# A Mamba stage: more products with B on GpSimd, the Silu of the gate in its own unit, the last product with C on VectorE

**Profiler page.** One profiled execution on the slowest core, in us unless ns is written; L12 is line 12 of the kernel. 1 busy time (PEld: TensorE's weight loads), 2 busy tenths in 40 slices (PEclk: granted clock), 3 DMA queues, 4 the chain that ended last, 5 costly groups with the idle time before them and its releaser, 6 DMA issues. The chain is left out here.

```text
span 1946.7 us, 26915 instructions
## 1 busy us (share of the span) xinstructions
PE 1765.5 (91%) x9655; PEld 1384.4 (71%) x9655; DVE 1449.5 (74%) x2228; ACT 1065.2 (55%) x1856; POOL 1038.8 (53%) x625
## 2 busy tenths in 40 slices
PE   6888989898988889766799999999999899999999
PEld 2555566665656566555688888888888688888888
DVE  4899999999999999999766656665344765555555
ACT  5875767777686776777433333333433433333433
POOL 2898899989899898988721111112445311111111
PEclk9999999999999999998999999999999999999999
DMA  6223223322323223252000000000000000000000
GB/s 186 87 83 99 90 89 92 97 89 89 98 85 95 90 91 92 88 178 70 1 1 1 0 0 1 1 22 6 1 1 0 1 11 11 11 11 11 8 13 14
DMA packets 57363, 97.97 MB, mean 50 GB/s; under 512 B 10928, under 2 KB 11056, under 8 KB 57136
## 3 DMA queue, kind: packets, MB, share of 16 engines
q1 hardware_dynamic: 57264, 96.74, 15.7%
HBM read 92.00 MB, written 4.72 MB: 50 GB/s over the span
## 5 line engine op out<-in xcount | busy, mean ns | idle before, releaser
L380 POOL TENSOR_TENSOR m_U<-m_U,m_C 128x1024 f32<-128x1024 f32 x256 | 603.6, 2367 | 58.6 <-DVE m_U L878 48.2
L517 PEld LDWEIGHTS m_y<-ident,m_U 128*128 128x128 f32 x2048 | 248.5, 146 | 116.7 <-issue 74.1
L878 DVE TENSOR_TENSOR_SCAN m_U<-m_dA,m_carry,m_U 128x512 f32<-128x512 f32 x256 | 311.9, 1264 | 7.1 <-ACT m_dA L749 6.6
L878 DVE TENSOR_TENSOR_SCAN m_U<-m_dA,m_U 128x512 f32<-128x512 f32 x256 | 296.5, 1203 | 14.5 <-ACT m_dA L749 11.0
L517 PE MATMUL m_y<-ident,m_U 128*128 128x128 f32 x2048 | 280.2, 282 | 26.8 <-POOL m_U L380 26.8
L749 ACT ACTIVATE m_dA<-high,m_negA 128x512 f32<-128x512 f32 x256 | 172.8, 685 | 84.1 <-DVE m_U L878 83.7
L749 ACT ACTIVATE m_dA<-even,m_negA 128x512 f32<-128x512 f32 x256 | 171.2, 684 | 64.5 <-DVE m_U L878 62.9
L1084 POOL TENSOR_TENSOR SW<-g_Rt 128x1024 f32<-128x1024 f32 x16 | 31.6, 1997 | 258.3 <-ACT g_Rt L1270 258.3
L501 PE MATMUL m_psB<-m_stack,m_pick 128*128 128x512 f32 x208 | 105.8, 508 | 59.6 <-DVE m_U L861 59.2
L1265 ACT ACTIVATE g_sil<-g_psG 128x512 f32<-128x512 f32 x96 | 57.5, 599 | 156.2 <-PE g_psG L1144 156.0
L1265 ACT ACTIVATE f_sil<-f_psG 128x512 f32<-128x512 f32 x96 | 57.5, 599 | 149.6 <-PE f_psG L1144 149.2
(11 more groups left out here) (367 smaller groups left out, 4347.6 us busy)
## 6 DMA issues: line engine op xcount, KB each, us to landing
m_C<-bc_rows SPq DMA_DIRECT2D x256, 256.0 KB, 3.2
m_B<-bc_rows SPq DMA_DIRECT2D x48, 256.0 KB, 3.6
even<-in_ffn_w SPq DMA_DIRECT2D x16, 256.0 KB, 5.2
out<-res SPq DMA_DIRECT2D x8, 512.0 KB, 2.8
res<-in_x SPq DMA_DIRECT2D x1, 3072.0 KB, 12.8
res<-in_x SPq DMA_DIRECT2D x2, 512.0 KB, 4.2
turned<-in_Wkvqu SPq DMA_DIRECT2D x1, 1024.0 KB, 5.0
high<-in_in_w SPq DMA_DIRECT2D x1, 512.0 KB, 4.5
```

Source lines behind the costliest of these rows:

```text
L380: pool.tensor_tensor(u, u, C[:, M % C_RING, :].unsqueeze(1).to_broadcast([P, PE_E, CHUNK]), ALU.mult).then_inc(hc_ready, 1)
L517: last = nc.tensor.matmul(y[:, t, j * P:(j + 1) * P], U[:, M % U_RING, j, t * P:(t + 1) * P], ident[:, :], start=False, stop=n == N - 1, i ...
L878: nc.vector.tensor_tensor_scan(u, dA[:, s % A_RING, :], u, carry[:, e, n:n + 1] if q else 0.0, ALU.mult, ALU.add).then_inc(scan_done, 1)
```

**Starting point.**

| | us |
|---|---|
| median of 3 runs (lowest, highest) | 1954.39 (1948.84, 1954.95) |
| the profiled execution | 1948.66 |
| span of the profile | 1946.7 |
| busy: TensorE, VectorE, ScalarE, GpSimd | 1765.5, 1449.5, 1065.2, 1038.8 |
| VectorE busy in 440 to 540 us | 96.16 |
| GpSimd busy in 340 to 440 us, in 440 to 540 us | 88.53, 91.46 |

**Reference program.**

```python
x = x + mamba(layernorm(x), ...)
x = x + ffn(layernorm(x), ...)
x = x + attention(layernorm(x), ...)
x = x + ffn(layernorm(x), ...)

# mamba, E = 512 channels, N = 16 states, 4096 tokens in batches of 1024
rn = resid * rsqrt(mean(resid * resid, -1) + EPS) * norm_w
skip, x_in = rn @ skip_w.T, rn @ in_w.T
x = silu(causal_conv(x_in, conv_w) + conv_b)
delta = softplus(x @ wd1.T @ wd2.T + wd2_b)
Bm, Cm = x @ wB.T, x @ wC.T
def step(h, inp):                       # over the tokens
    h = exp(delta * A) * h + (delta * x) * B
    y = sum over n of h * C
y = (ys + x * W_D) * silu(skip)
return resid + y @ out_w.T
```

**Modification.** Of the 32 products with B in a chunk, GpSimd makes seven in even chunks and eight in odd ones, where it made six. The Silu of the gate moves from unit 13, where it followed the Silu of x, to unit 2 of the next slot table (unit 10 in chunk 0), with a table load of its own. The last unit's product with C is made by VectorE, and TensorE's order at the end of the stage changes with it. Of the subtractions that make the low parts of the ffn weights, GpSimd makes two quarters at the end of the Mamba stage, where it made one, and the ffn makes the other two.

```diff
-    ON_POOL, AHEAD = (4, 9, 14), 3
+    ON_POOL, AHEAD = ((3, 7, 10, 14), (4, 9, 14), (3, 7, 11, 14), (3, 6, 10, 14)), 3
...
-                          for d, name in ((0, "turn0"), (0, "turn1"), (2, "query"))]}
-        ACT_AT = {0: ("turn0", "turn1"), 1: ("in0",), 3: ("cv0",), ... 12: ("cv3",), 13: ("silu",),
+                          for d, name in ((0, "turn0"), (0, "turn1"), (2, "query"))] + [(29, "back1", CHUNKS - 1)]}
+        ACT_AT = {0: ("turn0", "turn1"), 1: ("in0",), 2: ("silu_g",), 3: ("cv0",), ... 12: ("cv3",), 13: ("silu_x",),
...
+        FIRST_GATE = 10
...
-        pool_units = [M for M in range(ALL_UNITS) if M % N in ON_POOL]
+        pool_units = [M for M in range(ALL_UNITS) if M % N in ON_POOL[M // N % (2 * PASSES)]]
...
 # GpSimd
-                pool.wait_ge(C_ready[M % C_RING], 16 * (M // C_RING + 1))
-                pool.tensor_tensor(u, u, C[:, M % C_RING, :].unsqueeze(1).to_broadcast([P, PE_E, CHUNK]),
-                                   ALU.mult).then_inc(hc_ready, 1)
+                if M < ALL_UNITS - 1:
+                    pool.wait_ge(C_ready[M % C_RING], 16 * (M // C_RING + 1))
+                    pool.tensor_tensor(u, u, C[:, M % C_RING, :].unsqueeze(1).to_broadcast([P, PE_E, CHUNK]),
+                                       ALU.mult).then_inc(hc_ready, 1)
...
-            pool.wait_ge(hi_ready, 1)
-            pool.tensor_tensor(shared.weights[1][:, 0, :], shared.even[:, 0, :],
-                               shared.weights[0][:, 0, :].bitcast(FP32), ALU.subtract)
+            pool.wait_ge(last_product, 1)
+            for i in range(2):
+                pool.wait_ge(hi_ready, i + 1)
+                pool.tensor_tensor(shared.weights[1][:, i, :], shared.even[:, i, :],
+                                   shared.weights[0][:, i, :].bitcast(FP32), ALU.subtract)
...
 # TensorE
-                pe.wait_ge(hc_ready, M + 1)
+                if M < ALL_UNITS - 1:
+                    pe.wait_ge(hc_ready, M + 1)
+                else:
+                    pe.wait_ge(last_product, 1)
...
+                if M == ALL_UNITS - 1:
+                    last_out(0, 0)
                 if M >= 2:
                     nsum(M - 2)
-            last_out(0, 0)
             nsum(ALL_UNITS - 2)
+            nsum(ALL_UNITS - 1)
             last_out(1, 0)
-            nsum(ALL_UNITS - 1)
...
 # ScalarE
+                if M == FIRST_GATE:
+                    silu_gate(0)
+                    nc.scalar.preload_act_table_set(EXP_LN_SET)
                 for name, k in parts_of(ACT_AT, M):
-                    if name == "silu":
-                        if k + 1 < CHUNKS:
-                            silu_x(k + 1)
-                        silu_gate(k)
+                    if name[:4] == "silu" and (name, k) != ("silu_g", 0):
+                        (silu_x if name == "silu_x" else silu_gate)(k)
                         nc.scalar.preload_act_table_set(EXP_LN_SET)
...
 # VectorE
+            M = ALL_UNITS - 1
+            dve.wait_ge(C_ready[M % C_RING], 16 * (M // C_RING + 1))
+            dve.wait_ge(scan_done, PE_E * ALL_UNITS)
+            u = U[:, M % U_RING, :, :]
+            nc.vector.tensor_tensor(u, u, C[:, M % C_RING, :].unsqueeze(1).to_broadcast([P, PE_E, CHUNK]),
+                                    ALU.mult).then_inc(last_product, 1)
             part("gate1", CHUNKS - 1)
...
 # ffn, GpSimd
-                low(1)
-                chunk(0, meanwhile=low)
+                low(2)
+                chunk(0)
+                pool.wait_ge(C_ready, 1)
                 low(3)
```

**Forecast.** The prediction took VectorE to bound the Mamba stage, with GpSimd its equal or the limit in even chunks. Its terms, -13 - 6 - 2 + 8 = -13 us, gave 1941 us, range 1927 to 1956.

**Outcome.** Change in run time: -1.7%.

The changed kernel takes 1918.85 us (median of 4 runs, 1917.6 to 1920.38) against 1952.32 us for the kernel before, measured beside it: ratio 0.983, 95% interval 0.981 to 0.985, so about 33 us faster. The profiled execution has a span of 1915.9 us against 1946.7 us, 30.8 us less.

| stretch | before, us | after, us | difference |
|---|---|---|---|
| start to the first gate multiply | 111.67 | 114.33 | +2.66 |
| to the gate multiply 13 passes later | 716.53 | 690.59 | -25.94 |
| to the last gate multiply | 106.14 | 100.56 | -5.58 |
| to VectorE's first instruction of the ffn | 7.98 | 9.30 | +1.32 |
| the rest | 1004.38 | 1001.12 | -3.26 |

The account below looks back on a forecast made before the run.

Parts of the forecast that it names:

- VectorE is the engine that sets the pace, and each moved product is worth about 1.1 us: Mamba stage: VectorE is the tight engine; moving 12 products to GpSimd saves at most 14 us, some 13 after overlap.
- GpSimd becomes the equal or the limit in even chunks, its lag reaches VectorE through TensorE's order, and 8 us must be taken back: Mamba stage, even chunks: GpSimd needs about 105 us against VectorE's 102 to 109; its lag gives back 8 us.
- Splitting the Silu is worth 6 us: Mamba chunks: ScalarE's longest absence shortens, against two more table loads per chunk; 0.8 us a chunk, 6 us faster.
- The end of the stage is worth 2 us: Mamba stage's end: last product and one block of output matmuls leave the path before the last sum; 2 us faster.

**Why the forecast had the right sign and less than half the size.**

The forecast was 1941 us with a range of 1927 to 1956 us; 1918.85 us were measured, outside the range. The main cause of the gain is the new pattern of products: it alone made the kernel 17.9 us faster (1932.34 against 1950.19 us), by two means that were also measured apart, fewer products on VectorE (7.5 us) and a better place for the first one of a pass (12.8 us). In the traces of the whole change a steady pair of chunks is 8.97 us shorter: 3.4 us of products, 2.8 us of waits for the spread of B, 2.5 us of waits for ScalarE's decay. Step by step:

- *VectorE is the engine that sets the pace, and each moved product is worth about 1.1 us.* Right for a product: VectorE is busy for 104 us of an odd chunk of 106 us after the change, and a product took 1.12 us start to start. But the 13 us for 12 of them left out what follows. With only the number changed the kernel became 7.5 us faster; in the odd chunk that was looked at VectorE met a new wait of 1.24 us for the decay, and one wait for the spread of B took 2.50 instead of 0.88 us, in a stretch where TensorE's granted clock was 0.54.
- *GpSimd becomes the equal or the limit in even chunks, its lag reaches VectorE through TensorE's order, and 8 us must be taken back.* This step failed, and it is the largest error. GpSimd did become the equal, busy for 102.81 of the 106.00 us of an even chunk, but VectorE's waits for the spread of B fell in a steady pair of chunks from 4.3 to 1.5 us instead of rising. The limit was one product away: with eight instead of seven in even chunks VectorE waited 2.42 and 2.23 us for GpSimd's products, and the even chunk grew by 2.2 us. The path was another one, too: VectorE's scans waited for these products themselves, not for TensorE. In its place the runs showed a gain that the forecast had not looked for. Most of the waits for the spread of B in the steady chunks stood behind the gate multiply, with which VectorE multiplies the sums y by the gate: behind it TensorE has 3.9 us to go until the next spread is begun, while VectorE had work for two scans only, as the product of unit 4 was GpSimd's. With GpSimd's product moved from unit 4 to unit 3 in three of four passes, so that VectorE makes that of unit 4 meanwhile, and nothing else changed, the kernel took 1941.43 us against 1954.26 us, 12.8 us faster with no product fewer on VectorE. The rows of waits for the spread of B were in the forecast; what the spread itself was waiting for was not asked.
- *Splitting the Silu is worth 6 us.* The mechanism is right: the waits of 2.27 and 2.10 us behind the two Silus in an even and an odd chunk became 0.47 and 0.30 us. Alone it brought 4.4 us (1949.84 against 1954.26 us). The forecast left out that chunk 0, where the Silu of the gate had to go to unit 10, loses by it: 6.5 us of waits where there were 2.3 us. In a steady pair the Silu is worth 3.6 us, read between the kernel with the new pattern alone and the whole change. The pair of the Silu alone shows 2.0 us, but one wait for the spread of B in it took 2.65 instead of 1.00 us, behind a stretch where TensorE's granted clock was 0.71, and this accounts for the difference.
- *The end of the stage is worth 2 us.* By itself this part brought 3.8 us, nearly all of it in a place that the forecast left out. The forecast let 1.9 us of output matmuls follow GpSimd's last product, but they began at 931.53 us, while that product ran until 932.61, so that only 0.8 us of them came behind it. The last sum moved up by 1.6 us, but the stage now ends behind GpSimd's second subtraction and gave 1.3 us of that back. In the ffn TensorE's wait of 4.07 us for the first experts became 0.55 us, as GpSimd's last subtractions no longer run beside VectorE's four sums ahead of it (two of these took 1.78 and 1.74 us beside them, and take 0.75 us without); the program behind the stage is 3.3 us shorter.

The single gains, 17.9 + 4.4 + 3.8 us, make 26.1 us of the 33 us, and each of them is known to within 2 to 3 us. Much of the gap goes away when runs of like clock are compared. The kernel before took 1948.8 to 1950.3 us in the runs with a mean granted clock of 0.971 or 0.972, and 1953.5 to 1955.6 us at 0.966 to 0.968. The pattern alone ran at 0.964 to 0.967, while four of the seven runs beside it ran at 0.971 or more; against the two at 0.967 (1953.53 and 1954.99 us) it is 21 to 23 us faster. The whole change ran at 0.971 and 0.972, and is about 31 us faster than the kernel before at that clock. So 29 to 31 us stand against 31 us, and no run shows that the parts need each other.

The place of the product matters in one more way, which was read from all eight traces and not tried by itself. Leaving out the last chunk, where the clock falls in every kernel, TensorE's granted clock fell behind 10 of the 64 gate multiplies whose pass has GpSimd's product at unit 4, and behind none of the 40 with it at unit 3. Why it falls behind some and not behind others stays open.

On the price of a moved product, the Trainium skill, "GPSIMD Engine Reference" (opening paragraphs), calls VectorE roughly twice as fast in ordinary elementwise arithmetic; the trace agrees, 2.37 against 1.20 us for the product of 128 x 1024. By that rule a moved product costs GpSimd two of the units that it saves VectorE, and that is a good exchange here only until GpSimd is as full as VectorE, as the eighth product in even chunks showed.

**What to carry to other kernels.**

When an engine waits for a short helper operation (here one matmul of 0.5 us), ask what stands ahead of the helper in its engine's program order, and which of the waiting engine's own work could fill that time; where an offloaded piece is placed can be worth as much as how many are offloaded. Before a gap between the parts of a change and the whole is put down to how the parts act on one another, compare runs at like clock: here the kernel before alone differed by 5 us with its mean granted clock. Add up the occupied time of the engine that takes over the work, and try one piece more, to know how far away its limit is.

**What the runs showed of the hardware.**

TensorE's granted clock fell for a stretch of 3.7 us in the midst of a stage, with 1.00 in the 6 us ahead of it and the 3 us behind it, after the same 2 us of idle time that left it alone in another kernel: 18 matmuls took 3.67 us at a mean of 0.54 and 2.03 us at 1.00. Of its two levels, 1.2 and 2.4 GHz, these are nearly all the lower one and all the upper one.

A VectorE operation with both inputs in SBUF took longer while GpSimd was at work. With only the place of the product changed, the subtraction zs of 128 x 1024 began at 926.20 us, just behind GpSimd's subtraction (it ended at 926.17), and took 1.22 us. It took 2.71 us before (from 935.48, while GpSimd's subtraction ran to 937.11) and 3.42 us after (from 906.62, while GpSimd's first subtraction ran to 908.96). In these two it ended 1.08 us after GpSimd's instruction did. The sums over SW in the ffn, 128 x 512, took 1.78 and 1.74 us beside GpSimd's subtractions and 0.74 us without. The Trainium skill, "SBUF — State Buffer", section "Who interferes with whom", says that a VectorE instruction with two SBUF inputs contends with a GpSimd instruction that reads SBUF; these times of zs agree with it. The scans and the products with B, which read one of their inputs from PSUM, took 1.20 to 1.27 us each in the mean in both kernels, though GpSimd was busy for 97% of the even chunk that was looked at after the change.
